# Moving 1 MB weight loads and code stores from SyncE's DMA queue to ScalarE's, in a fused attention kernel

**Profiler page.** One profiled execution on the slowest core, in us unless ns is written; L12 is line 12 of the kernel. 1 busy time (PEld: TensorE's weight loads), 2 busy tenths in 40 slices (PEclk: granted clock), 3 DMA queues, 4 the chain that ended last, 5 costly groups with the idle time before them and its releaser, 6 DMA issues. The chain is left out here.

```text
span 1621.9 us, 24716 instructions
## 1 busy us (share of the span) xinstructions
PE 1477.0 (91%) x6993; PEld 937.9 (58%) x6993; DVE 1226.8 (76%) x2135; ACT 875.9 (54%) x1433; POOL 890.9 (55%) x1148
## 2 busy tenths in 40 slices
PE   5699999999999889899784999999999968999997
PEld 3466666556565566655532455555555447887885
DVE  4867677777868677677662788888888848999986
ACT  4156666666565556555453555555555535555552
POOL 3166676585675757656462343343333316777775
PEclk9899999999999989999878999999999989999998
DMA  6757849485694865937941344444444653556522
GB/s 201 227 163 211 258 150 273 143 249 161 185 277 128 229 190 176 289 108 226 251 115 55 95 114 109 109 116 107 107 107 109 190 146 120 167 165 203 166 86 62
DMA packets 252172, 265.32 MB, mean 164 GB/s; under 512 B 139932, under 2 KB 162984, under 8 KB 247720
## 3 DMA queue, kind: packets, MB, share of 16 engines
q1 hardware_dynamic: 252072, 264.14, 57.4%
HBM read 149.50 MB, written 82.87 MB: 143 GB/s over the span
## 5 line engine op out<-in xcount | busy, mean ns | idle before, releaser
L724 ACT ACTIVATE a_probs<-a_sc 128x512 f32<-128x512 f32 x512 | 300.5, 595 | 288.5 <-PE a_sc L608 284.7
L843 DVE TENSOR_REDUCE a_negmax<-a_mx 128x1 f32<-128x512 f32 x512 | 339.0, 675 | 108.1 <-PE a_mx L591 107.3
L938 POOL TENSOR_TENSOR a_acc<-a_acc,a_probs 128x512 f32<-128x512 f32 x248 | 311.6, 1285 | 11.1 <-ACT a_probs L724 9.7
L938 POOL TENSOR_TENSOR a_acc<-a_probs 128x512 f32<-128x512 f32 x124 | 156.9, 1285 | 247.9 <-ACT a_probs L724 247.0
L591 PE MATMUL a_mx<-a_stack 96*128 96x512 f32 x512 | 231.0, 451 | 40.3 <-DVE a_negmax L843 22.3
L1089 PE MATMUL bank<-wcode,b_xq 128*128 128x512 bf16 x1024 | 229.3, 383 | 11.1 <-DMA b_xq<-b_xcode 11.1
L608 PE MATMUL a_sc<-a_stack 97*128 97x512 f32 x512 | 217.7, 427 | 21.0 <-DMA a_stack<-a_mrow 19.5
L1089 PEld LDWEIGHTS bank<-wcode,b_xq 128*128 128x128 bf16 x1024 | 100.5, 98 | 135.0 <-DMA b_xq<-b_xcode 12.5
L854 DVE RECIPROCAL a_attn<-a_den 128x128 f32<-128x128 f32 x128 | 120.8, 947 | 71.1 <-PE a_den L646 58.6
L591 PEld LDWEIGHTS a_mx<-a_stack 96*128 96x128 f32 x512 | 103.1, 201 | 114.4 <-DVE a_negmax L843 55.0
L1127 ACT ACTIVATE b_sig<-bank,b_tok 128x512 f32<-128x512 f32 x128 | 87.4, 683 | 94.0 <-PE bank L1089 91.9
(11 more groups left out here) (165 smaller groups left out, 2637.0 us busy)
## 6 DMA issues: line engine op xcount, KB each, us to landing
a_stack<-spill SPq DMA_DIRECT2D x192, 256.0 KB, 6.8
spill<-k_part SPq DMA_DIRECT2D x64, 512.0 KB, 3.5
ctx_t<-k_wo SPq DMA_DIRECT2D x16, 1024.0 KB, 9.8
c_ct<-ctx_t SPq DMA_DIRECT2D x8, 2048.0 KB, 7.9
a_stage<-in_x_dram SPq DMA_DIRECT2D x32, 256.0 KB, 5.1
a_stage<-in_ctx_dram SPq DMA_DIRECT2D x32, 256.0 KB, 3.1
a_wsum<-in_L_ffn_w_gate_dram SPq DMA_DIRECT2D x8, 1024.0 KB, 6.1
attn_t<-a_attn SPq DMA_DIRECT2D x32, 256.0 KB, 4.6
```

The source lines that it names most:

```text
L724: nc.scalar.activation(probs[:, k, j, :], sc[i % 2][:], ACT.Exp, scale=SCALE).then_inc(exp_done, 1)
L843: nc.vector.tensor_reduce(negmax[:, g % 2, j, t:t + 1], mx[i % 2][:], axis=AX.X, op=ALU.max, negate=True).then_inc(mx_done, 1)
L938: nc.gpsimd.tensor_tensor(acc[:, j], probs[:, 0, j] if k == 1 else acc[:, j], probs[:, k, j], ALU.add)\
```

**Timings so far.**

| what | value |
|---|---|
| median of 3 runs | 1622.26 us (1620.95 to 1627.36) |
| the profiled execution | 1623.71 us, span 1621.9 us |
| PE busy | 1477.0 us (91%) |
| DVE busy | 1226.8 us (76%) |
| POOL busy | 890.9 us (55%) |
| ACT busy | 875.9 us (54%) |
| the one data queue, q1 | 264.14 MB, 57.4% of the 16 DMA engines' span |

**Computes.**

```python
x = x + jnp.tanh(g_xattn[0]) * _L0_xattn_ref(_layernorm(x, axis=-1), ctx_1024, ctx_1024, L0_xattn_W_Q, ...)
x = x + jnp.tanh(g_ffn[0]) * _L0_ffn_ref(_layernorm(x, axis=-1), L0_ffn_w_gate, L0_ffn_w_up, L0_ffn_w_down)
x = x + jnp.tanh(g_xattn[1]) * _L1_xattn_ref(_layernorm(x, axis=-1), ctx_1024)
x = x + jnp.tanh(g_ffn[1]) * _L1_ffn_ref(_layernorm(x, axis=-1), L1_ffn_weight, ...)

def _mha(Q, K, V, ...):                     # 16 heads of 32
    scores = jnp.einsum('bhqd,bhkd->bhqk', q, k) / jnp.sqrt(jnp.float32(D_K))
    attn = jax.nn.softmax(scores, axis=-1)
    out = jnp.einsum('bhqk,bhkd->bhqd', attn, v)

def _weight_quant(w):                       # w_gate, w_up, w_down: 4 MB each
    scale = 1.0 / jnp.clip(jnp.mean(jnp.abs(w)), 1e-05)
    wq = jnp.clip(jnp.round(w * scale), -1.0, 1.0) / scale
```

**Change tried.** The loads for the sums and for the codes, and the stores of the codes, are issued by ACT, at the same ticks. SP keeps the other transfers, among them the store of `w1_code`, whose landing ACT now awaits ahead of its first load.

```diff
                     elif name == "uload":
-                        n = b * G + args[0]
-                        if n == SUM_FIRST and args[1] == "sum":
-                            sp.wait_ge(q_step, QSTEPS)
-                            sp.dma_start(w1_code, wsum[:].rearrange("p (c e) -> p c e", c=C)).then_inc(q_stored, 16)
-                            sp.wait_ge(q_stored, 16)
-                        if SUM_FIRST <= n < SUM_FIRST + UNITS and args[1] == "sum":
...
-                            sp.dma_start(wsum[:].rearrange("p (o i) -> p o i", o=per), src).then_inc(s_loaded, 16)
...
-                            sp.dma_start(wsum[:].rearrange("p (o i) -> p o i", o=per), src).then_inc(u_loaded, 16)
-                    elif name == "ustore" and b * G + args[0] in CODE_IN:
-                        k = CODE_IN[b * G + args[0]]
-                        sp.wait_ge(u_code, k + 1)
-                        sp.dma_start(code_t[k].rearrange("p (a n) -> p a n", a=4), codes).then_inc(u_stored, 16)
+                    elif name == "uload" and b * G + args[0] == SUM_FIRST and args[1] == "sum":
+                        sp.wait_ge(q_step, QSTEPS)
+                        sp.dma_start(w1_code, wsum[:].rearrange("p (c e) -> p c e", c=C)).then_inc(q_stored, 16)
...
+                    elif name == "uload":
+                        n = (it + shift) * G + args[0]
+                        if n == SUM_FIRST and args[1] == "sum":
+                            act.wait_ge(q_stored, 16)
+                        if SUM_FIRST <= n < SUM_FIRST + UNITS and args[1] == "sum":
+                            k = n - SUM_FIRST
+                            if k:
+                                act.wait_ge(summed, 2 * k)
+                            per, src = unit(k)
+                            nc.scalar.dma_start(wsum[:].rearrange("p (o i) -> p o i", o=per), src).then_inc(s_loaded, 16)
+                        if n in CODE_IN and args[1] == "code":
+                            k = CODE_IN[n]
+                            if k:
+                                act.wait_ge(u_stored, 16 * k)
+                            else:
+                                act.wait_ge(summed, 2 * UNITS)
+                            per, src = unit(k)
+                            nc.scalar.dma_start(wsum[:].rearrange("p (o i) -> p o i", o=per), src).then_inc(u_loaded, 16)
+                    elif name == "ustore" and (it + shift) * G + args[0] in CODE_IN:
+                        k = CODE_IN[(it + shift) * G + args[0]]
+                        act.wait_ge(u_code, k + 1)
+                        nc.scalar.dma_start(code_t[k].rearrange("p (a n) -> p a n", a=4), codes).then_inc(u_stored, 16)
```

More of the change, by code:

```diff
@@ L475, in window @@
                         sp.dma_start(attn_t[bass.ds(b, 1), g], attn[:, g % 2, :]).then_inc(stored[g % 2], 16)
-                    elif name == "uload":
-                        n = b * G + args[0]
-                        if n == SUM_FIRST and args[1] == "sum":
-                            sp.wait_ge(q_step, QSTEPS)
-                            sp.dma_start(w1_code, wsum[:].rearrange("p (c e) -> p c e", c=C)).then_inc(q_stored, 16)
-                            sp.wait_ge(q_stored, 16)
-                        if SUM_FIRST <= n < SUM_FIRST + UNITS and args[1] == "sum":
[L483 to L486, removed]
-                            sp.dma_start(wsum[:].rearrange("p (o i) -> p o i", o=per), src).then_inc(s_loaded, 16)
[L488 to L494, removed]
-                            sp.dma_start(wsum[:].rearrange("p (o i) -> p o i", o=per), src).then_inc(u_loaded, 16)
-                    elif name == "ustore" and b * G + args[0] in CODE_IN:
-                        k = CODE_IN[b * G + args[0]]
-                        sp.wait_ge(u_code, k + 1)
-                        sp.dma_start(code_t[k].rearrange("p (a n) -> p a n", a=4), codes).then_inc(u_stored, 16)
+                    elif name == "uload" and b * G + args[0] == SUM_FIRST and args[1] == "sum":
+                        sp.wait_ge(q_step, QSTEPS)
+                        sp.dma_start(w1_code, wsum[:].rearrange("p (c e) -> p c e", c=C)).then_inc(q_stored, 16)
                     elif name == "uturn" and b == NB - 1:
```

**Effect.** Run time went up by 0.59%.

The kernel after takes 1632.74 us in the median of 20 runs (1626.1 to 1638.67), beside 1623.87 us for the kernel before (20 runs, 1616.52 to 1627.94). The ratio is 1.0059, 95% interval 1.0045 to 1.0073. The single profiled execution of after took 1637.16 us (span 1635.4 us), 4.4 us over the median, and that of before 1623.71 us (span 1621.9 us), at its median.

What follows compares the result with a forecast made beforehand. PE was taken to set the pace where the units are prepared. 1622.3 + 3 (issues) + 0.5 (w1_code wait) - 2 (small transfers) gave about 1624 us, range 1613 to 1636.

Steps and rivals of the forecast that it cites:

- PE sets the pace: Where the units are prepared, PE is busy 283.78 of 300 and 364.98 of 400 us, only 51 us idle.
- a fifth of 14 us of issues among the exponentials reaches PE: 24 issues stand mostly among ACT's exponentials; two score banks let PE go on, so only a fifth reaches it: +3 us.
- the wait for the landing of the quantised last weight: ACT's wait for w1_code's landing stands in a burst: under 1 us, entered in the sum as +0.5 us.
- small transfers gain 2 us: Small transfers no longer queue behind a megabyte: 2 us taken of the 7.6 + 3.3 us of PE's and ACT's waits.
- a load on ACT may wait in mid-group for the landing of the code store: Opposite tail: such a load on ACT waits a microsecond or more each time, giving near 1638 us.
- the strongest way to the other side: The queue held the row of maxima and spills; most of 10.9 us returns, more PE idle time closes: 1612 us.

**Why the prediction came out as it did.**

The main cause of the slowdown, by 0.59% or 8.9 us, is the loads for the codes that stand in ACT's list in the middle of a group, at tick 38 (eight of the twelve), where ACT, which computes the exponentials that PE waits for, first has to wait for the landing of a code store. With the twelve alone put back on SP's queue the kernel took 1624.0 us (ratio 0.9998), and with all on ACT's queue but the eight 32 ticks later 1617.69 us (0.9960). Most of it, 0.46 of 0.59% by the medians, comes from the four that stand in the first group of a batch: with these four alone moved later the ratio was 1.0013 (0.9994 to 1.0032), and in the traces the four groups took 120.2 us where they took 111.8, while all other groups together took the same. There the code store, for whose landing each load waits because it reuses the buffer, runs beside the 1 MB context stores and the fills of SP's queue and lands in up to 9.9 us instead of 4.6 at most. ACT stood still 12.8 us in four waits, PE idled 4.8 us behind it and, behind the longest, went on at a lower clock (0.69). The wait is not all of it: with the code stores put back on SP's queue, where ACT waited for none of them, the ratio was still 1.0025 (1.0007 to 1.0044). A likely reason, not shown, is the loads running beside SP's transfers: SP waited for the landing of spills 49.9 us there and 49.4 us in the changed kernel, instead of 35.5 us, before it could issue the fills. But with the four loads moved later SP waited as long (49.6 us) at 1.0013.

How much of the 0.46% is the wait itself is open. The lateness of the load behind the wait is not the harm: with the loads moved later they went out 9.2 to 11.8 us behind the code store, with the waits 7.8 to 9.9 us, and the kernels with the later ones were the faster. A wait of 6.9 us in all, with the loads on SP's queue, cost nothing that could be measured (0.9998 and 1.0003 with it), one of 6.1 us with late loads on ACT's queue 0.0034, each give or take some 0.003, and no experiment but the changed kernel itself had a wait as long as the 5.1 us one.

Point by point:

- That PE sets the pace and that the time would hardly move, with slower the likelier side: the time rose to 1632.74 us, inside the range of 1613 to 1636, but by 8.9 us where about 1.5 were forecast. Within 0.5%, held at 0.62, it was not. That the time lies in the range is owed to its width, not to the sum, whose terms were for the most part not what acted.
- That a fifth of 14 us of issues among the exponentials reaches PE, +3 us: this step failed. With all 36 issues on ACT and only the loads for the codes later, the kernel was not slower than before but 0.4% faster. In the trace an issue begins while an exponential is still running (exponential at 436.67 us for 0.60, store issued at 436.77 us), so issues hardly take time from ACT.
- That the wait for the landing of the quantised last weight, in a burst, costs under 1 us: it held as far as the traces tell, as the time up to the row of maxima of group 14 is 1.5 us shorter than before (405.71 for 407.21).
- That small transfers gain 2 us, no longer queueing behind a megabyte: the reason was wrong, and whether any gain came can't be told. PE's waits for the row of maxima fell from 16.2 to 13.7 us at equal work, hardly more than their scatter. The transfers themselves did not gain. Beside a load on another queue, a spill landed in 4.7 us in the median from 405 to 820 us, where it took 3.8, the row of maxima in 3.7 where it took 1.8, and only the fills came faster (6.7 for 7.2). The late row of maxima did no harm by itself: it took 3.6 us too in the kernel with the eight loads moved later, which was the fastest. The Trainium skill says in "DMA: Bandwidth & Descriptors", Issuing engines are not separate DMA queues, that transfers issued by different engines end up on the same 16 DMA engines and interleave. The trace agrees: one queue took 57.4% of the engines' span before for 264.14 MB, and the two took 50.6 + 6.0 = 56.6% after for as many bytes (232.68 + 31.46 MB).
- That a load on ACT may wait in mid-group for the landing of the code store, a microsecond or more each time: this mechanism was right, but it stood only as the tail near 1638 us and not in the sum. In the kernel before the code store took 3.3 to 4.6 us to land, and a wait of ACT added to that kernel at the same place cost nothing and left no row in the trace; on the new queue it took up to 9.9 us, and four waits came of it, 12.8 us in all, the longest 5.1 us.
- That the strongest way to the other side, 1612 us, is the return of most of the waits for the row of maxima and the spills: it did not come. PE's waits for the row of maxima kept 13.7 of 16.2 us, and ACT's for spills were 4.4 us where they had been 3.3. Something near it came with the loads moved later (1617.69 us), from their tick: the four last groups of a batch took 93.8 instead of 100.8 us with it, and as long when every transfer was on SP's queue (ratio 0.9982).

**What to carry to other kernels.**

- Before a DMA with a wait is moved into the list of an engine that computes, price the wait with the landing time that the transfer will have on its new queue, among what will run beside it there, and not with the one it has in its old place. If that comes to more than the buffers ahead of the consumer hold, move it to a later place in the list: 32 ticks for eight loads turned a ratio of 1.0059 into 0.9960 here.
- One queue in order is also a schedule. Taking a large transfer out of it lets it run beside small ones that others wait for, and ends the pause that its own wait gave the transfers behind it. Here the spills then landed in 4.7 instead of 3.8 us.
- Compare traces at equal work. By a fixed window PE's waits for the row of maxima grew (7.6 to 9.8 us); at equal work they fell (16.2 to 13.7 us), and only that cut showed that the whole loss stood in four groups.
- The cost of issuing was the wrong thing to count: 36 issues of 0.3 to 0.6 us on ACT cost nothing that could be measured.

**What the runs showed of the hardware that was not expected.**

- An issue of the same 1 MB load for the codes (of `w_gate`) took 0.38 us on ACT in the median and 0.54 us on SP, and an issue on ACT went on beside a running activation.
- After PE had idled 3.14 us, the next matmuls of scores took 0.63 us instead of 0.40 for some 3 us. Such stretches are part of why 5.2 of the 8.4 us lost appear as busy time of PE and not as waits: 2.9 us of it stand in the four first groups of a batch (107.03 for 104.14 us), and 1.6 us in the one group before the longest wait, where the clock was 0.50 for 4 us.
